# One output region for the expert results, with each pair added in two serial halves of 64 rows

## What was changed

The second half of the list no longer points into a second region. A pair's result goes out as two indirect adds of 64 rows, the second started when the first has landed; the gather of a later pair is issued between them. `list_out` holds the two halves side by side in partitions 0 to 63. The second region of `out`, its four zero fills and the final merge are gone, and the waits on `added` count two adds per pair.

```diff
@@ -232,14 +232,13 @@
         token_no = sb("token_no", [TILE, SPAN], F16)
         own_slot = sb("own_slot", [P, SPAN])
         empty_row = sb("empty_row", [P, 1])
-        out_half = sb("out_half", [P, 1])
         rowsum = sb("rowsum", [TILE, TILES])
         token = sb("token", [P, EPAIRS])
         row_f = sb("row_f", [P, EPAIRS])
         row_in = sb("row_in", [P, EPAIRS], U32)
-        row_out = sb("row_out", [P, EPAIRS], U32)
+        row_out = sb("row_out", [CAP, EPAIRS, 2], U32)
         list_in = sb("list_in", [P, ROUND], U32)
-        list_out = sb("list_out", [P, ROUND], U32)
+        list_out = sb("list_out", [CAP, ROUND, 2], U32)
         w_now = sb("w_now", [P, ROUND])
 
 
@@ -332,7 +331,6 @@
         list_cp = sem("list_cp")
         list_out_cp = sem("list_out_cp")
         mem_zero = sem("mem_zero")
-        merged = sem("merged")
 
         def tile_rows(a, t, c):
             return a[bass.ds(t * TILE, TILE), :].rearrange("t (c q) -> t c q", c=c)
@@ -396,7 +394,7 @@
         RT_MASK, RT_PLACE, RT_ONE_HOT, RT_STEPS = 8, 9, 11, 12
         RT_CHOICE = 3
         LISTED = 5
-        ZEROED = 16 * (2 + ALL // (2 * P))
+        ZEROED = 32
 
         block = ctx.enter_context(nc.Block())
 
@@ -480,7 +478,7 @@
                 load_again(sp, 1, down, 2 * j + 6, j + 2)
             load_again(sp, 0, down, EPAIRS - 1, EPAIRS // 2 - 1)
 
-            sp.wait_ge(merged, 16)
+            sp.wait_ge(added, 16 * (2 * EPAIRS + TILES))
 
 
         @block.gpsimd
@@ -542,8 +540,6 @@
             pool.wait_ge(mem_zero, 1)
             pool.dma_start(table[TOK:ALL, :], zeros[0:CAP, 0:ROW]).then_inc(zero_out, 16)
             pool.dma_start(out[TOK:ALL, :], zeros[0:CAP, 0:HID]).then_inc(zero_out, 16)
-            for a in range(ALL, 2 * ALL, 2 * P):
-                pool.dma_start(out[a:a + 2 * P, :].rearrange("(p r) n -> p (r n)", p=P), zeros).then_inc(zero_out, 16)
             add_beta(0)
             with pool.Fori(0, TILES - 1) as t:
                 mask_scores(t)
@@ -568,8 +564,14 @@
 
                 pool_done(sy_ev, t)
                 pool.dma_start(out[bass.ds(t * TILE, TILE), :], s_y[0:TILE, :], accum_op=ALU.add).then_inc(added, 16)
-                held(pool, added, 16 * (pairs + t) + 16, carry_p)
+                held(pool, added, 16 * (2 * pairs + t) + 16, carry_p)
                 pool.sem_inc(s_added, 1)
+
+            def add_half(q, h):
+                nc.gpsimd.indirect_dma_start(
+                    out=out, out_offset=bass.IndirectOffsetOnAxis(ap=list_out[:, q, h:h + 1], axis=0),
+                    in_=ys[q][CAP * h:CAP * h + CAP], in_offset=None, bounds_check=ALL - 1, oob_is_err=True,
+                    compute_op=ALU.add).then_inc(added, 16)
 
             def expert_turn(q, pair, r, more):
                 first = isinstance(pair, int) and r == 0
@@ -579,14 +581,13 @@
                 tiles = 1 if first else r + shared
                 pool_done(y_ev, pair)
                 pool_done(list_out_cp, pair)
-                nc.gpsimd.indirect_dma_start(
-                    out=out, out_offset=bass.IndirectOffsetOnAxis(ap=list_out[:, q:q + 1], axis=0),
-                    in_=ys[q], in_offset=None, bounds_check=2 * ALL - 1, oob_is_err=True,
-                    compute_op=ALU.add).then_inc(added, 16)
+                add_half(q, 0)
                 if more:
                     gather_again((q + 1) % ROUND, pair + ROUND + 1)
 
-                held(pool, added, 16 * (pair + tiles) + 16, carry_p)
+                held(pool, added, 16 * (2 * pair + tiles) + 16, carry_p)
+                add_half(q, 1)
+                held(pool, added, 16 * (2 * pair + tiles) + 32, carry_p)
                 pool.sem_inc(added_all, 1)
 
             pool.wait_ge(x2_out, 16 * TILES)
@@ -606,10 +607,7 @@
             for pair in range(EPAIRS - 2 * ROUND, EPAIRS):
                 expert_turn(pair % ROUND, pair, pair // ROUND, pair + ROUND + 1 < EPAIRS)
 
-            pool.dma_start(out[0:TOK, :].rearrange("(p r) n -> p (r n)", p=TOK // 8),
-                           out[ALL:ALL + TOK, :].rearrange("(p r) n -> p (r n)", p=TOK // 8),
-                           accum_op=ALU.add, max_dma_last_dim=4 * HID).then_inc(merged, 16)
-            pool.wait_ge(merged, 16)
+            pool.wait_ge(added, 16 * (2 * EPAIRS + TILES))
 
 
         @block.scalar
@@ -1024,8 +1022,6 @@
 
             patch_stats(0)
             v.wait_ge(consts, 2)
-            for h in range(2):
-                nc.vector.memset(out_half[CAP * h:CAP * h + CAP, :], float(h * ALL - 1))
             nc.vector.tensor_reduce(own_slot[:, :], ident[:, :].rearrange("p (g s) -> p s g", s=SPAN), AX.X, ALU.add)
             patch_norm(0)
             patch_stats(1)
@@ -1074,7 +1070,9 @@
             nc.vector.tensor_tensor(row_f[:, :], row_f[:, :], token[:, :], ALU.add).then_inc(ls, 1)
             v.wait_ge(ls, 4)
             nc.vector.tensor_scalar(row_in[:, :], row_f[:, :], -1.0, None, ALU.add)
-            nc.vector.tensor_scalar(row_out[:, :], row_f[:, :], out_half[:, 0:1], None, ALU.add).then_inc(ls, 1)
+            for h in range(2):
+                ins = nc.vector.tensor_scalar(row_out[:, :, h], row_f[CAP * h:CAP * h + CAP, :], -1.0, None, ALU.add)
+            ins.then_inc(ls, 1)
             v.wait_ge(ls, LISTED)
 
 
@@ -1106,7 +1104,7 @@
                 nc.vector.tensor_copy(hT[i][0:I - full * P, full, :], bank[3][0:I - full * P, full * P:(full + 1) * P])\
                     .then_inc(hT_ev, 1)
                 reusable(v, added_all, pair, ROUND)
-                nc.vector.tensor_copy(list_out[:, q:q + 1], row_out[:, bass.ds(pair, 1)]).then_inc(list_out_cp, 1)
+                nc.vector.tensor_copy(list_out[:, q:q + 1, :], row_out[:, bass.ds(pair, 1), :]).then_inc(list_out_cp, 1)
 
             def expert_turn(q, p, r):
                 looped = not isinstance(p, int)
@@ -1463,7 +1461,7 @@
     args = [nc.dram_tensor(f"in_{k}", arrays[k].shape, _mybir.dt.from_np(arrays[k].dtype), kind="ExternalInput").ap()
             for k in _INS]
     hid = arrays['w_tok'].shape[1]
-    out = nc.dram_tensor("out_0", (2 * (batch * n + CAP), hid), _mybir.dt.float32, kind="ExternalOutput").ap()
+    out = nc.dram_tensor("out_0", (batch * n + CAP, hid), _mybir.dt.float32, kind="ExternalOutput").ap()
     build(nc, *args, out)
     r = _run(nc, [{f"in_{k}": arrays[k] for k in _INS}], core_ids=[0])
     return r.results[0]["out_0"][:batch * n].reshape(batch, n, hid)
```

## What the kernel has to compute

```python
def _moe_infer(x, gate_w, w_gate, w_up, w_down):
    ...
    valid = pos < CAP
    slot = jnp.where(valid, pos, CAP)
    buf = jnp.zeros((E, CAP + 1, H), x.dtype).at[flat_i, slot].set(x[token_ids])
    g = jnp.einsum('ech,ehi->eci', buf, w_gate)
    u = jnp.einsum('ech,ehi->eci', buf, w_up)
    y = jnp.einsum('eci,eih->ech', jax.nn.silu(g) * u, w_down)
    out_slots = y[flat_i, slot] * (flat_w * valid)[:, None]
    return out_slots.reshape(T, K, H).sum(axis=1)
...
h = h + _L0_attn_ref(_layernorm(h, axis=-1), ...)
h = h + _L0_ffn_ref(_layernorm(h, axis=-1), ...)   # experts + shared expert
```

## Baseline

| | us |
|---|---|
| median of 3 runs (lowest to highest) | 830.41 (829.78 to 835.46) |
| the profiled execution, its span | 844.7 |
| TensorE matmul busy | 686.2 (81%) |
| GpSimd busy | 172.4 (20%) |
| GpSimd idle ahead of the scattered adds (32 times) | 310.3, of it 199.3 until ScalarE's eviction |
| DMA share of the chain that ended last | 49% |

### One profiled run, no edit

The page is one execution under the profiler, slowest core; times in us unless marked ns, Lnnn a source line. Parts: engine busy times, 40 slices in busy tenths (PEclk is TensorE's granted clock), DMA queues, the critical chain, the costliest instruction groups (busy, mean ns, idle before and its releaser), DMA issues.

```text
span 844.7 us, 10453 instructions
## 1 busy us (share of the span) xinstructions
PE 686.2 (81%) x3328; PEld 336.1 (40%) x3328; DVE 318.3 (38%) x657; ACT 166.7 (20%) x365; POOL 172.4 (20%) x147
## 2 busy tenths in 40 slices
PE   4879989797898956599997987887978989978850
PEld 2334444444344433345543433433434434434410
DVE  2377979798887855611110110111111110100100
ACT  2133242322224121211111111111011111111110
POOL 3321312212130320203212122122121121211010
PEclk9989999999999977699999999999999999999985
DMA  9911410101101144688999999999999999999945
GB/s 277 409 44 31 154 47 0 47 6 41 26 21 45 48 161 177 189 276 292 326 343 323 317 336 304 312 336 316 333 332 327 350 331 341 314 323 321 281 86 102
DMA packets 60879, 182.46 MB, mean 216 GB/s; under 512 B 7059, under 2 KB 7187, under 8 KB 60219
## 3 DMA queue, kind: packets, MB, share of 16 engines
q1 hardware_dynamic: 50890, 158.06, 53.6%
q0 software_dynamic: 9968, 24.14, 13.4%
HBM read 165.27 MB, written 18.87 MB: 218 GB/s over the span
## 4 chain that ended last, share of the span: by engine, by line
DMA 49%; DVE 19%; PE 18%; issue 8%; ACT 2%; POOL 1%; DVEq 0%; SPq 0%; POOLq 0%
DMA ring<-in_w_down 9%; DMA work<-in_w_down 9%; DMA ring<-in_w_gate 8%; DMA work<-in_w_gate 8%; DMA ring<-in_w_up 8%; DMA work<-in_w_up 5%; PE bank L1150 4%; PE bank L1168 3%; PE bank L1360 3%; DVE work L972 3%; PE bank L1145 2%; DVE work L889 2%; PE bank L1223 2%; PE bank L1270 1%; DVE st_h L829 1%
## 5 line engine op out<-in xcount | busy, mean ns | idle before, releaser
L1105 DVE COPY work<-bank 128x256 f32<-128x256 f32 x32 | 13.6, 425 | 281.6 <-PE bank L1368 281.6
L1150 PE MATMUL bank<-wmem,work 128*120 128x512 f32 x256 | 114.0, 597 | 0.9 <-ACT work L640 0.8
L582 POOL DMA_INDIRECT out<-work,list_out x32 | 51.0, 1592 | 310.3 <-ACT work L750 199.3
L1360 PE MATMUL bank<-ring,work 128*64 128x352 f32 x512 | 87.1, 486 | 15.2 <-DMA ring<-in_w_up 13.7
L1360 PE MATMUL bank<-work 128*64 128x352 f32 x488 | 80.6, 470 | 19.6 <-DMA work<-in_w_up 15.4
L1270 PE MATMUL bank<-wmem,work 128*120 128x352 f32 x256 | 80.9, 470 | 2.3 <-DVE work L987 2.3
L536 POOL TENSOR_TENSOR work<-work,seen 120x480 f32<-120x480 f32 x32 | 45.7, 1453 | 137.4 <-ACT work L670 137.4
L1168 PE MATMUL bank<-wmem,work 128*120 128x512 f32 x128 | 64.7, 653 | 5.9 <-issue 3.0
L1360 PEld LDWEIGHTS bank<-ring,work 128*64 128x64 f32 x512 | 42.6, 144 | 63.1 <-issue 45.2
L1150 PEld LDWEIGHTS bank<-wmem,work 128*120 128x120 f32 x256 | 45.3, 183 | 55.4 <-issue 54.8
L1145 PE MATMUL bank<-ident,work 120*128 120x120 f32 x192 | 33.0, 320 | 39.0 <-DVE work L980 23.9
(11 more groups left out here) (136 smaller groups left out, 743.3 us busy)
## 6 DMA issues: line engine op xcount, KB each, us to landing
ring<-in_w_gate SPq DMA_DIRECT2D x32, 704.0 KB, 7.4
ring<-in_w_up SPq DMA_DIRECT2D x32, 704.0 KB, 6.1
work<-in_w_up SPq DMA_DIRECT2D x31, 704.0 KB, 5.8
work<-in_w_gate SPq DMA_DIRECT2D x30, 704.0 KB, 7.2
ring<-in_w_down SPq DMA_DIRECT2D x32, 512.0 KB, 5.7
work<-in_w_down SPq DMA_DIRECT2D x31, 512.0 KB, 5.5
ring<-in_w_down SPq DMA_DIRECT2D x16, 384.0 KB, 7.6
work<-in_w_down SPq DMA_DIRECT2D x15, 384.0 KB, 6.7
```

What stands on the lines that cost most here:

```text
L582: nc.gpsimd.indirect_dma_start(out=out, out_offset=bass.IndirectOffsetOnAxis(ap=list_out[:, q:q + 1], axis=0), in_=ys[q], in_offset=None, ...
L1150: ins = pe.matmul(b[0:TILE, 0:cols], of[:, c, :], w[:, c, :], start=(c == 0), stop=(c == n - 1))
L1360: ins = pe.matmul(bank[b][CAP * h:CAP * h + CAP, 0:I], xgT[i][:, c, CAP * h:CAP * h + CAP], w[h][:, c, :], start=(c == 0), stop=(c == KH - 1))
```

## A guess before measuring

Expert stage bound by weight loads, a pair about every 14 us, with GpSimd's adds just keeping up. Merge -15.1 us plus end adds +8 us gave -7 us, eased to -5 us for a possible backlog: 825 us, range 815 to 858.

## Timing with the edit

The edit cost 4.8% of the run time.

The changed kernel takes 877.57 us (median of 4 runs, 872.10 to 879.88), against 832.78 us for the kernel before in the same comparison. The ratio on record is 1.0482, 95% interval 1.0436 to 1.0529, which is about 40 us (36 to 44); the two medians lie 44.8 us apart, so the loss is 40 to 45 us. Ratios here are formed over runs in the fast state and are not always the quotient of the medians. The prediction was 825 us with a range of 815 to 858 us.

A forecast was written before the change was run, and what follows sets the result against it.

The forecast's parts named there:

- What the merge held: End of the kernel: removing the final merge after the last add takes away 15.1 us.
- Fills and regions count nothing: Zero fills: they leave a stretch in which nothing waits for them, so their removal counts 0.
- It just keeps up: Expert stage: GpSimd's queue, about 12 us a pair, takes 56 us a round with the shared add, against 57 us.
- the landing of one half under load: Expert stage: a 64-row add lands in an estimated 5.2 us under weight traffic, against 7.5 us for a full add.
- 3.9 us forecast: Undisturbed add of 64 rows: estimated at 3.9 us, against 4.84 us for the whole add.
- The 57 us of a round: Expert stage: time for a round of four pairs, with TensorE taking a pair about every 14.2 us.
- The adds at the end: Behind TensorE's end: the last two pairs' adds stand in one queue, 9.6 us instead of 5.8 us each, adding 8 us.
- The halves queue behind the gather: GpSimd's queue in the expert stage: each pair's second half also queues behind the gather, 7.4 us.
- The way to the other side: Expert stage: halves land in about 6.5 us, rounds cost 65 us, TensorE waits, 875 us; slower by over 1% 0.30.

The follow-up runs named there:

- run 1264: Not a run label: in the window 480 to 780 us TensorE had run 1264 matmuls in the kernel before, against 1139 in the changed one.

## Afterwards

### Why the prediction was wrong

The main cause of the measured outcome: the second serial landing per pair makes GpSimd's queue of adds the slowest thing in the expert stage. Each pair's 128 rows now go out as two halves of 64 rows, and each add must have landed before the next may start. A round of four pairs and one tile of the shared expert then takes 66.8 us (the mean of five rounds), where the weights had set 60.5 us before. With the split alone (two regions and the final merge kept) the kernel took 893.76 us against 839.77 us, a ratio of 1.0656; with the same two half adds issued back to back under one wait it took 833.78 us, no different from before.

- **What the merge held.** The prediction took 15 us away for it. With the merge alone left out the kernel took 824.04 us, a ratio of 0.9807, 16 us less (13 to 19); the traces show 12 us. This step held.
- **Fills and regions count nothing.** It gave the zero fills 0 us. Split alone (+55 us) and merge alone (-16 us) add up to 39 us, and the whole change measured 40 us by its ratio, so nothing is left, within some 5 us, that fills or the single region would have to explain.
- **"It just keeps up": this is the step that failed.** The prediction set a round of four pairs at 56 us of GpSimd's queue against 57 us of weights, with 5.2 us for the landing of one half under load. In the round of the changed kernel from 611.41 to 679.82 us, 68.4 us, the chain of waits has the shared add with 7.88 us, eight halves with 51.0 us together, 6.4 us each, and nine gaps of 1.06 us between a landing and the next issue. Over the forecast these are 51.0 - 8 x 5.2 = 9.4 us for the halves, 8 x 0.16 = 1.3 us for their gaps (0.9 us forecast, though its own rows had shown 1.1) and 1.3 us for the shared add: from 56 to 68 us. Over five rounds it was 66.8 us, which leaves about 6.2 us for a half. The mis-sized term is the half's landing: 5.2 us forecast, 6.2 to 6.4 us measured. Four of the nine in the chain (start us, us, what):

```profile
611.41 7.88 DMA out<-work
...
620.44 5.16 DMA out<-work,list_out
...
634.21 3.56 DMA out<-work,list_out
...
638.64 8.75 DMA out<-work,list_out
```

- **How the half came to be too low.** The prediction gives no working for 5.2 us. Where no loads run it was near: 3.9 us forecast, 3.5 to 3.7 us measured at the end. Under load half the rows took less off than it assumed: the median fell from 7.5 to 5.9 us, and the instruction on GpSimd hardly got shorter, 1.59 us for 128 rows and 1.42 us for 64. Scaling the loaded 7.5 us as the prediction had scaled the undisturbed 4.84 us (to 3.9 us) would have given 6.0 us. And a sum over a round wants the mean in the loaded stage, about 6.2 us, not the median of all 64, which takes in the quick ones at the end. With the weight loads cut to a quarter or half of their bytes the median half landed in 3.8 us, so the traffic sets most of the rest. The Trainium skill, page "DMA: Bandwidth & Descriptors", section "Latency and other measured facts", says that most of a DMA's fixed cost is the access latency of HBM and that lighter HBM load makes it smaller; the trace agrees in direction, 5.9 against 3.8 us. The Trainium skill, same page, section "Anatomy of one DMA — SWDGE (gpsimd) path", gives 2.0 us plus bytes over 436 GB/s for a whole DMA; for the 128 KB of a half that is an estimate of 2.3 us. The trace shows more, counted from the issue: 3.6 us on quiet engines and 5.9 us under the weight traffic. Without the 1.4 us of GpSimd's instruction it is 2.2 us, like the estimate, and 4.5 us.
- **A limit read as an average.** The 57 us of a round were four times 14.2 us, the mean over all 32 pairs of the kernel before. Its pairs did not come evenly: its first shared add and seven pairs took 83.5 us (370.51 to 453.97 us), some 11 us a pair, and the five rounds behind them 60.5 us each. So the steady stage had 3.5 us a round more room than the prediction thought, and the start had none: at the first shared add inside the pair loop GpSimd was already 23.5 us late (477.50 against 453.97 us), and it lost another 31.5 us in the next five rounds. The last round gave 14.5 us back, as few loads ran beside it, and 40.5 us were left. The last pair took 3 us longer and the end of the span some 10 us less, which makes the 33.6 us between the two spans (844.7 and 878.3 us). The profiled execution of before was 12 us longer than its median, so the spans understate the 40 us that the runs show.
- **The adds at the end.** The prediction added 8 us for the halves of the last two pairs behind TensorE's end, at 9.6 us a pair. The pairs there took 8.8 to 9.3 us, but when TensorE ended six halves and a shared add had still to start, those of three pairs and not of two; what the end would cost without a backlog no run shows.
- **The halves queue behind the gather.** The prediction let the second half queue behind the gather. With the gather moved behind the second half the kernel took 875.09 us against 877.57: the place of it changes nothing that matters.
- **The way to the other side.** The prediction named what happened as its strongest rival: halves that land in about 6.5 us, a round of 65 us, TensorE waiting for adds, 875 us in all. The traces show 6.2 to 6.4 us and 66.8 us, and 877.57 us were measured. The mechanism was right; that the time fits so closely is partly luck. By its own terms the round sums to 66.8 us and the kernel to 830 + 56 - 7 = 879 us, and it took 8 us from each of seven rounds alike, where the traces show 23.5 us lost over the first seven pairs, 6.3 us in each of five rounds, and 14.5 us gained at the end. A slower kernel was given a chance of 0.30, and the range of 815 to 858 us left the rival out; a balance of 56 against 57 us, resting on an estimated landing time, should have had the two outcomes about even and a range that reaches over both.
- **How it showed.** From 400 to 480 us TensorE waited for no gather, though GpSimd was already falling behind. From 480 to 800 us it stood 61.2 us in 14 waits for gathers, which GpSimd issues from the same queue, and 0.7 us for weights; in the kernel before, from 480 to 780 us, it had waited 37 us for weights and for no gather. DMA throughput from 480 to 780 us fell from 326 to 309 GB/s.

The windows 480 to 780 us of the kernel before and of the changed one (us, busy time of each engine, granted clock, DMA share, GB/s):

```profile
480.00:780.00 300.00, 258.19 (x1264) 125.38 (x1260) 37.95 (x153) 43.23 (x95) 55.66 (x43) 0.97 1.00 326
```

```profile
480.00:780.00 300.00, 238.25 (x1139) 116.22 (x1137) 33.66 (x135) 39.23 (x88) 74.38 (x58) 0.90 0.95 309
```

In the same 300 us TensorE ran 1139 matmuls where it had run 1264. The mean granted clock fell from 0.97 to 0.90 of full speed as well, and the mean matmul took 209 ns instead of 204. That is no cause here: from 480 to 800 us the chain of work that set the time is 74% landings of halves, 12% landings of shared adds and 13% gaps, with neither TensorE nor a weight load in it.

### What to carry to other kernels

A queue whose every step waits for the landing of the last is an engine of its own: add up its landings per round, from rows of the loaded stage and with the gaps, and hold the sum against the stage's limit, however idle the page shows the issuing engine (24% busy here, while the landings of its halves were 41% of the chain). Halving such a transfer does not halve its time (7.5 to 5.9 us here), so splitting one add into two serial ones lengthens the queue by much: from an estimated 41 us a round to 66.8 us. Where the parts go to places that cannot collide, issuing them together under one wait cost nothing here (833.78 against 839.77 us), and the final merge that this needs, 16 us, is cheaper than the 55 us of the second wait. The Trainium skill, "DMA: Bandwidth & Descriptors", section "Rules for kernel authors", asks for unique indices within one scattered add; that is what the regions or the halves are for, and no run here shows what happens without it.

### What the runs showed of the hardware

- GpSimd's instruction for a scattered add hardly depends on the rows: 1.42 us for 64, 1.59 us for 128.
- The landing of one 64-row add (128 KB, counted from its issue) depends more on other traffic than on its size: 3.6 us once the weight loads have ended, 3.8 us in the median beside light weight loads, 5.9 us beside the full ones, and from 3.56 to 8.75 us in the one round shown. An add of 128 rows took 4.84 us without loads and 7.5 us beside them.
- Between a landing and the start of the next add that waited for it lay 1.06 us in the mean of nine in that round.
- Two scattered adds of 64 rows to separate regions, issued 0.30 us apart under one wait, cost the kernel no more time than one of 128 rows (ratio 0.9948, 0.9886 to 1.0011).
